# Self-attention's divisor from the reciprocals in four column strips, in place of a spread copy on GpSimd

## What was changed

The tile `rinv_wide`, its copy on GpSimd and its semaphore are taken out. TensorE's weights for the divisor are now the reciprocals themselves, read with a step of zero: for each of two token blocks and each of four heads one matmul of 32 columns against the identity, into the head's own strip of 32 partitions. TensorE waits for the reciprocals instead of the copy. The reciprocal on VectorE is taken at a lag of 4 slots in place of 5.

```diff
-        rinv_wide = sb("rinv_wide", [P, TB, HG, HD])
...
-        HI_LAG, LO_LAG, DMA_LAG, RINV_LAG, WIDE_LAG, AV_LAG, R_LAG, ON_LAG, OT_HI_LAG, OT_LAG = 1, 2, 2, 5, 6, 7, 7, 8, 9, 9
+        HI_LAG, LO_LAG, DMA_LAG, RINV_LAG, AV_LAG, R_LAG, ON_LAG, OT_HI_LAG, OT_LAG = 1, 2, 2, 4, 7, 7, 8, 9, 9
...
-                g = group_at(h, WIDE_LAG, n)
-                if g is not None:
-                    before = groups_before(h, WIDE_LAG, n)
-                    wait(pool, r_done, before)
-                    pool.sem_inc(tick_pool, 1)
-                    pool.wait_ge(rinv_done, before + 1)
-                    pool.sem_inc(tick_pool, 1)
-                    nc.gpsimd.tensor_copy(rinv_wide[:], free_ap(rinv[:, g, :, :], 0, [[HG, TB], [1, HG], [0, HD]]))\
-                        .then_inc(wide_done, 1)
...
-                pe.wait_ge(wide_done, before + 1)
+                pe.wait_ge(rinv_done, before + 1)
                 for q in range(TB):
-                    m = nc.tensor.matmul(o_ps[:, 1, q * P:(q + 1) * P],
-                                         rinv_wide[:, q, :, :].rearrange("p j d -> p (j d)"), ident[:],
-                                         start=True, stop=True)
+                    for j in range(HG):
+                        m = nc.tensor.matmul(o_ps[j * HD:(j + 1) * HD, 1, q * P:(q + 1) * P],
+                                             free_ap(rinv[:, g, q, j:j + 1], 0, [[0, HD]]), ident[:],
+                                             start=True, stop=True)
                 m.then_inc(r_done, 1)
```

More of the change, by code:

```diff
@@ L115, in self_attention @@
         v_mid_done, v_done = sem("v_mid_done"), sem("v_done")
-        rinv_done, wide_done, av_done, r_done, rs_done = (sem(n) for n in (
-            "rinv_done", "wide_done", "av_done", "r_done", "rs_done"))
+        rinv_done, av_done, r_done, rs_done = (sem(n) for n in (
+            "rinv_done", "av_done", "r_done", "rs_done"))
         on_done, ot_hi_done, ot_done = sem("on_done"), sem("ot_hi_done"), sem("ot_done")
```

## What the kernel has to compute

```python
def _L0_attn_ref(x, w_qkv, w_out):          # x is 8 x 256 x 512 float32, 16 heads of 32
    qkv = (x @ w_qkv).reshape(b, s, 3, HEADS, HEAD_DIM)
    q, k, v = (qkv[:, :, 0], qkv[:, :, 1], qkv[:, :, 2])
    scores = jnp.einsum('bqhd,bkhd->bhqk', q / scale, k)
    scores = jnp.where(causal_mask[None, None], scores, NEG)
    attn = jax.nn.softmax(scores, axis=-1)
    out = jnp.einsum('bhqk,bkhd->bqhd', attn, v).reshape(b, s, HIDDEN)
    return out @ w_out
x = x + _L0_attn_ref(_layernorm(x, axis=-1), L0_attn_w_qkv, L0_attn_w_out)
...
```

## The kernel as it stood

| | |
|---|---|
| time, median of 3 runs | 865.14 us (862.89 to 865.21) |
| profiled execution, its own time | 865.61 us |
| profiled execution, span from first to last instruction | 863.9 us |
| mean granted TensorE clock | 0.916 |
| TensorE (PE) busy | 700.5 us, 81% of the span |
| VectorE (DVE) busy | 507.3 us, 59% |
| ScalarE (ACT) busy | 311.4 us, 36% |
| GpSimd (POOL) busy | 311.7 us, 36% |
| divisor's matmuls (line 502), first and last start | 55.0 us, 393.3 us |

### One profiled run, no edit

The page is one execution under the profiler, slowest core; times in us unless marked ns, Lnnn a source line. Parts: engine busy times, 40 slices in busy tenths (PEclk is TensorE's granted clock), DMA queues, the critical chain, the costliest instruction groups (busy, mean ns, idle before and its releaser), DMA issues. The chain is left out here.

```text
span 863.9 us, 19090 instructions
## 1 busy us (share of the span) xinstructions
PE 700.5 (81%) x6040; PEld 620.7 (72%) x6041; DVE 507.3 (59%) x1456; ACT 311.4 (36%) x984; POOL 311.7 (36%) x534
## 2 busy tenths in 40 slices
PE   5578787868686869665989999999999998509995
PEld 5468676858576767544878889888898997407884
DVE  4587574757666575542856465554646555554664
ACT  3455363545545454531432323131322324312221
POOL 0565454454646363641610010101010114545662
PEclk9789998989998999976799999999999999758999
DMA  9166463545454444741942131212223124516630
GB/s 345 48 109 84 86 126 79 130 89 121 97 112 97 105 80 88 133 107 51 353 180 98 50 98 49 97 51 94 73 73 98 48 73 141 152 43 203 198 120 24
DMA packets 142885, 95.07 MB, mean 110 GB/s; under 512 B 110846, under 2 KB 115070, under 8 KB 142720
## 3 DMA queue, kind: packets, MB, share of 16 engines
q1 hardware_dynamic: 137184, 82.00, 36.6%
q0 software_dynamic: 5664, 12.61, 4.7%
HBM read 56.14 MB, written 18.77 MB: 87 GB/s over the span
## 5 line engine op out<-in xcount | busy, mean ns | idle before, releaser
L397 ACT ACTIVATE prob<-prob,shift 128x128 f32<-128x128 f32 (+1 forms) x256 | 114.5, 449 | 170.4 <-POOL shift L326 170.4
L58 PE MATMUL b_bank<-w_hi 128*128 128x256 f32 (+1 forms) x576 | 119.9, 331 | 7.2 <-DVE w_lo L1187 7.2
L999 ACT CAST w_hi<-b_bank 128x256 fp32r<-128x256 f32 (+1 forms) x144 | 60.2, 445 | 161.0 <-PE b_bank L58 143.2
L58 PE MATMUL b_bank<-w_lo,w_hi 128*128 128x256 f32 (+1 forms) x576 | 114.8, 322 | 0.0
L58 PE MATMUL b_bank<-w_hi,w_lo 128*128 128x256 f32 (+1 forms) x576 | 114.7, 322 | 0.0
L596 DVE CUSTOM_DVE_ANT_0 prob<-a_s,mask 128x128 f32<-128x128 f32 (+1 forms) x256 | 79.2, 347 | 49.2 <-PE a_s L472 48.9
L604 DVE TENSOR_TENSOR p_part<-prob,p_part 128x384 f16<-128x384 f32 x128 | 79.7, 622 | 42.9 <-POOL p_part L333 42.7
L58 PEld LDWEIGHTS b_bank<-w_hi 128*128 128x128 f32 x576 | 90.1, 196 | 15.7 <-DVE w_lo L1187 7.8
L58 PEld LDWEIGHTS b_bank<-w_lo,w_hi 128*128 128x128 f32 x576 | 90.8, 194 | 8.0
L1187 DVE TENSOR_TENSOR w_lo<-b_bank,w_hi 128x256 fp32r<-128x256 f32 (+1 forms) x144 | 68.4, 508 | 47.4 <-ACT w_hi L999 47.3
L58 PEld LDWEIGHTS b_bank<-w_hi,w_lo 128*128 128x128 f32 x576 | 90.7, 194 | 7.6
(11 more groups left out here) (169 smaller groups left out, 1360.0 us busy)
## 6 DMA issues: line engine op xcount, KB each, us to landing
stage<-in_w SPq DMA_DIRECT2D x8, 1024.0 KB, 5.5
xin<-in_x SPq DMA_DIRECT2D x8, 512.0 KB, 4.1
xr<-in_x SPq DMA_DIRECT2D x8, 512.0 KB, 4.2
x<-xr SPq DMA_DIRECT2D x8, 512.0 KB, 3.2
xin<-x SPq DMA_DIRECT2D x8, 512.0 KB, 4.6
b_cin_t<-in_ctx_t SPq DMA_DIRECT2D x8, 512.0 KB, 3.6
b_cin<-in_ctx SPq DMA_DIRECT2D x8, 512.0 KB, 3.5
xr<-x SPq DMA_DIRECT2D x8, 512.0 KB
```

The source lines that it names most:

```text
L58: ins = pe_matmul(out, a, b, start=first and i == 0, stop=last and i == len(steps) - 1)
L397: a = nc.scalar.activation(prob[:, e % NPROB, cols], prob[:, e % NPROB, cols], ACT.Exp, scale=-1.0, bias=shift[:, e, q:q + 1], accum_out=r ...
L999: nc.scalar.copy(hi, src).then_inc(job_hi, 1)
```

## On the chip

Run time went down by 6.1%.

| | before | after |
|---|---|---|
| time, median of 4 runs | 864.85 us (862.89 to 865.21) | 811.62 us (810.86 to 812.4) |
| ratio | | 0.9389, 95% interval 0.9372 to 0.9406 |
| profiled span | 863.9 us | 810.0 us |
| mean granted clock | 0.916 | 0.938 |

A forecast was written before the change was run, and what follows sets the result against it. It took TensorE and VectorE releasing each other in turn to bound self-attention: 11.43 us a group falls to about 10.3, saving 1.1 us in each of 32 groups, 35 us, giving 830 us, between 811 and 857.

The forecast's parts named there:

- TensorE's wait for the spread copy goes: Self-attention: TensorE's 61.5 us wait in 28 times for GpSimd's spread copy goes, minus 2.2 us a group.
- The copy is late because of its place, not its length: GpSimd in self-attention: the spread copy takes only 0.40 us but stands behind a probability copy of the same slot.
- the probability copy that the prediction names: GpSimd's program order: the probability copy of the same slot, said to stand ahead of the spread copy and delay it.
- The eight small float32 matmuls overlap in the column strips and cost 0.2 us a group at most: Divisor on TensorE: 16 records cost about the same as four did, 0.71 us, if strips overlap; 0.2 us allowed.
- Of 2.2 us a group, 1.1 stay won: Self-attention: TensorE then waits for VectorE at the next scores, so 1.1 us is saved in each of 32 groups, 35 us.
- 9.75 us as VectorE's period without its wait for scores: VectorE in self-attention: the group period of 11.43 us less its 1.68 us wait for scores.
- 9.06 + 0.2 as TensorE's work: TensorE per self-attention group: 9.06 us busy plus 0.2 for the divisor; with small waits about 9.4 us.
- about 10.3 us: Self-attention: expected group time after the change, from 11.43 us, as TensorE and VectorE release each other in turn.
- the clock only as something to be lost: Opposing case: strips don't overlap, 2.1 us more a group, denser TensorE loses granted clock, near 870 us; slower 0.10.
- What is given back: Self-attention: TensorE reaches the next scores earlier and must wait until VectorE has read the last ones; not all 2.2 us stays.
- The stages behind stay as they are: Stages after self-attention: no change in their time.
- the reciprocal is taken one slot earlier: VectorE in self-attention: the reciprocal is made one slot earlier still, so TensorE's wait before the divisor goes.

## Looking back

### Why the prediction had the cause right and the gain too small

The main cause of the 53.2 us: TensorE no longer waits, between the value products and the divisor, for a copy that GpSimd made late in its own program order. In the kernel before that wait summed to 68.3 us in the stage; with a wait for the same place in GpSimd's order put back into the changed kernel, and no copy, it took 857.4 us instead of 811.6.

- **TensorE's wait for the spread copy goes.** Right. It was 61.5 us in a window of 28 groups and is gone; TensorE shows no wait for the reciprocals instead.
- **The copy is late because of its place, not its length.** Right. The kernel before with the copy kept and moved ahead in GpSimd's order took 823.9 us; the changed kernel with the 0.40 us copy still made, and read by nobody, took 811.3. What stood ahead of the copy was more than the probability copy that the prediction names: in the slot with the longest wait also a wait of 1.90 us for ScalarE, the low half of the normalised output and two steps for V.
- **The eight small float32 matmuls overlap in the column strips and cost 0.2 us a group at most.** Right: 16 records take 0.61 us where four took 0.71. Put into the kernel before alone, the strips took 866.8 us against 864.0, a price of about 0.1 us a group, which shows only behind a wait. The Trainium skill, in TensorE: Matmul & The Clock Gate, Part 3 (packing small matmuls), describes several such matmuls running at once in the array; the trace agrees, with those 0.61 us.
- **Of 2.2 us a group, 1.1 stay won.** This step failed in size: 53.2/32 = 1.66 us stay, half as much again, and the measured 811.6 us lies at the very edge of the stated 811 to 857. The sum took 9.75 us as VectorE's period without its wait for scores, 9.06 + 0.2 as TensorE's work, and "about 10.3 us" as what the two engines would reach together. The six batch entries in mid-stage went from 45.4 to 37.9 us on average, that is from 11.35 to 9.46 a group. They saved 1.9 us a group; the beginning and the end of the stage saved less, which the sum, with 32 groups alike, did not have either. Both terms were too large, and for one reason:
  - The granted clock. The waits were not alike: three of 0.8 to 1.6 us in each batch entry and one of 5.08. Behind the long one the clock fell to the lower of its two levels, 1.2 GHz, and four matmuls of the output projection took 2.05 us, not 1.08; the stretch up to the next scores took 8.93 us at a mean granted clock of 0.66. The 9.06 us a group of TensorE held this time at half speed; in a batch entry of the changed kernel it is 34.55/4 = 8.64. The prediction named the clock only as something to be lost. How much it gave is shown by the kernel before with nothing but 36 idle matmuls put into each long wait: 848.5 us against 864.0, so 15.5 us. In the longest kind of batch entry, 2.52 of the 8.45 us won are TensorE's busy time and 5.93 are idle time. The Trainium skill, in TensorE: Matmul & The Clock Gate, Part 1, says that the array's clock is gated to half when TensorE has been idle and given back when it is busy; the trace agrees, with the 2.05 us behind the wait of 5.08 and 1.08 us later in the same projection.
  - The floor of 9.75 us still held another wait of VectorE, for the output projection on TensorE: 19.5 us in 28 groups, 0.70 each. It is gone from mid-stage after the change, and counted out the floor is 9.05. Most of it is the same clock: with the long wait filled, and the divisor released as late as before, this wait was 4.7 us.
- **What is given back.** TensorE was expected to wait for VectorE at the next scores. It hardly does (1.0 us in 60 to 345 us). It waits instead for the low half of the normalised output on GpSimd, about 2.0 us ahead of an output projection, which in mid-stage was hidden behind the old wait. At the stage's end it waits for the transposing DMA, 10.9 us in two waits, where it was 5.2 before.
- **The stages behind stay as they are.** Right: 453.4 us before and 453.3 after.

That the reciprocal is taken one slot earlier, which the prediction mentions as help, does nothing: at the old lag the changed kernel took 809.6 us. GpSimd's relief does nothing that the kernel's time shows. The gain is in what TensorE's wait hangs on, and some 15 of the 53 us of it come through the clock behind that wait.

What was not settled: the 12 us between the changed kernel and the one with the copy merely moved ahead. About half is the clock, which falls there in some batch entries behind a wait of 2.3 us where the changed kernel keeps it (5.6 of 10.6 us in the profiled executions); the rest was not tried. Nor was it shown why the clock falls behind some of these waits and not behind others of the same length.

### What to carry to other kernels

When an engine waits for a short helper copy, compare when its input was ready with when the copy ran. If several microseconds lie between, as here 4.9 for a copy of 0.40, the place in the helper's program order is the cost: read the input directly, or move the copy ahead of the steps that wait. When a period is worked out from a trace, ask of every other wait in it whether it hangs on the same late release, and look at the longest single wait apart from the mean: if the granted clock falls behind it, the matmuls that follow are part of the price.

### What the runs showed of the hardware

- Float32 matmuls with 32 columns of weights, one in each column strip, overlap: 16 records (eight matmuls of 128 rows against the identity) took 0.61 us, and from the start of the value products to the next projection it took 1.37 us, against 1.41 with two matmuls of 128 columns (in the kernel that kept the copy but made it earlier). The weights were read with a step of zero, so the operand itself did the spreading.
- How long TensorE had just waited did not alone decide whether its clock fell. With the copy kept and moved ahead, the projection behind three waits of 2.28 or 2.29 us fell to half speed (1.91 us for four matmuls), behind three of 2.25 or 2.28 us it did not, and behind one of 1.45 us it did (2.08 us). In the changed kernel, behind six waits of 2.00 or 2.01 us, it kept full speed in five and fell in one. Behind the seven waits of 5.08 us or more of the kernel before, it never kept it.
- Matmuls whose result nobody uses made the kernel faster, 848.5 against 864.0 us: the clock behind them stayed at 1.00 where it was 0.66, and the divisor behind the wait was released no earlier.
